# An fp4 feed-forward stage: rows a batch ahead, two row buffers, fillers, and its first inputs made in the stage before

### Which function is being tuned?

```python
def fp4_quant_dequant(x):                       # blocks of 16 along the last axis
    xb = x.reshape(shape[:-1] + (shape[-1] // 16, 16))
    scale = jnp.maximum(jnp.max(jnp.abs(xb), axis=-1, keepdims=True) / 6.0, 1e-12)
    idx = jnp.searchsorted(_MID, jnp.abs(xb / scale))
    return (_GRID[idx] * jnp.sign(xb / scale) * scale).reshape(shape)

def _L0_ffn_ref(x, w_gate, w_up, w_down):       # 128 -> 352 -> 128
    gate, y = fp4_linear(x, w_gate), fp4_linear(x, w_up)
    return fp4_linear(jax.nn.silu(gate) * y, w_down)
...
x = x + _L0_xattn_ref(_layernorm(x), ctx_768, ...)     # 16 heads, 4 batches of 512 rows
x = x + _L0_ffn_ref(_layernorm(x), ...)
x = x + _L1_xattn_ref(...)
x = x + _L1_ffn_ref(...)
```

### Which lines change?

In the attention's last batch, VectorE takes the statistics of batches 0 and 1 after the clamps of tiles 10 and 18, and ScalarE normalizes batch 0's rows after the exponential of tile 16. In its tail VectorE rounds those rows, GpSimd scales them after its power and shift of batches 1 and 2, TensorE turns the fp4 weights and ScalarE copies them out, and four filler matmuls follow the last product. In the fp4 stage every loop is unrolled. The hidden rows have two buffers; VectorE rounds the next batch's rows between the two gatings, rounds all four tiles in one pass (the last batch in two halves), and adds a batch later. TensorE makes the next batch's first two tiles, then ten fillers, before it goes on.

```diff
 # attend, GpSimd
-            for n, w4 in enumerate((w_gu[:].rearrange("p c d -> p (c d)"), w_dn[:])):
-                weight(n, w4)
-            on_pool_next(pool, range(B - 1))
+            weight(0, w_gu[:].rearrange("p c d -> p (c d)"))
+            on_pool_next(pool, [0])
+            weight(1, w_dn[:])
+            on_pool_next(pool, range(1, B - 1))
+            pool.wait_ge(xs_rounded, 1)
+            FourBits.scaled(nc.gpsimd, x_scale[:], xs[:], xq[:].rearrange("p t d -> p (t d)")).then_inc(xq_ready, 1)
+            pool.wait_ge(xq_ready, 1)
 # attend, TensorE, after the last batch
+            pe.wait_ge(ff_q, 1)
+            pe.wait_ge(probs_ready, B * N + 2)
+            for n in range(2 * FC):
+                last = nc.tensor.transpose(ps_s[:, n // FC, (n % FC) * FB:(n % FC + 1) * FB], w_gu[:, n, :], ident[0:FB, 0:FB])
+            last.then_inc(gu_psum, 1)
             pe.wait_ge(normed, B * 2 - 1)
             turn_sums(B - 1, 1)
+            pe.wait_ge(ff_q, 2)
+            pe.wait_ge(probs_clamped, B * N + 1)
+            for c in range(FC):
+                last = nc.tensor.transpose(ps_p[0:FB, 0, c * P:(c + 1) * P], w_dn[:, c * FB:(c + 1) * FB], ident[:])
+            last.then_inc(dn_psum, 1)
             turn_output(B - 1)
             output(B - 1)
+            keep_busy(nc, ident_b, ps_l[:], 4)
 # attend, ScalarE
+                    if not following and c == FIRST_ROWS + 6:
+                        moved_next(act, 0, xs[:].rearrange("p (t d) -> p t d", t=NT), x_res).then_inc(xs_ready, 1)
...
             lift(B - 1, 1)
+            act.wait_ge(gu_psum, 1)
+            nc.scalar.activation(guT[:], ps_s[:, :, 0:FFN], ACT.Copy).then_inc(gu_ready, 1)
+            act.wait_ge(dn_psum, 1)
+            nc.scalar.activation(dnT[:].rearrange("p c k -> p (c k)"), ps_p[0:FB, 0, :], ACT.Copy).then_inc(dn_ready, 1)
 # attend, VectorE
+                    if not following and c in (FIRST_ROWS, FIRST_ROWS + 8):
+                        statistics_next(v, ch, x_res, (c - FIRST_ROWS) // 8)
...
-            v.wait_ge(x_ready, B - 1)
-            for b in range(B - 2):
-                statistics_next(v, ch, x_res, b)
+            v.wait_ge(xs_ready, 1)
+            for k in range(5):
+                four.step(k, xs[:], 1)
             norm(B - 1, 1)
             guard(B - 1)
+            v.wait_ge(w_normed, 4)
+            for k in range(5, four.LAST - 1):
+                four.step(k, xs[:], 1)
+            four.step(four.LAST - 1, xs[:], 1).then_inc(xs_rounded, 1)
+            v.wait_ge(x_ready, B - 1)
             statistics_next(v, ch, x_res, B - 2)
             add(B - 1)
 # fp4_feed_forward, TensorE
-            inputs(0)
-            for t in range(NT):
-                widen(0, t)
-            narrow(0, FIRST)
-            with pe.Fori(0, B - 1) as b:
-                inputs(b + 1)
-                for t in FIRST:
-                    widen(b + 1, t)
-                narrow(b, SECOND)
-                for t in SECOND:
-                    widen(b + 1, t)
-                narrow(b + 1, FIRST)
-            narrow(B - 1, SECOND)
+            inputs(0)
+            for t in FIRST:
+                widen(0, t)
+            for b in range(B):
+                for t in SECOND:
+                    widen(b, t)
+                if b:
+                    for pair in (FIRST, SECOND):
+                        turn(b - 1, pair)
+                        narrow(b - 1, pair)
+                if b + 1 < B:
+                    inputs(b + 1)
+                    for t in FIRST:
+                        widen(b + 1, t)
+                    keep_busy(nc, ident_b, ps_x[:], 10)
+            for pair in (FIRST, SECOND):
+                turn(B - 1, pair)
+                narrow(B - 1, pair)
 # fp4_feed_forward, VectorE
+            def rounded(b):
+                v.wait_ge(h_ready, b * NT + NT)
+                if b:
+                    v.wait_ge(hq_ready, b * 2)
+                four.most(whole(h[b % 2]), 1, range(four.LAST - 1))
+                for k in range(2):
+                    four.ended(whole(h[b % 2]), slice(k * PAIR, (k + 1) * PAIR)).then_inc(h_rounded, 1)
...
-            with v.Fori(0, B - 1) as b:
-                ch.enter(b, 3 * (four.LAST - 1))
-                inputs(b + 1)
-                gated(b, SECOND)
-                narrow(b, SECOND)
-                gated(b + 1, FIRST)
-                narrow(b + 1, FIRST)
-                add(b)
-                ch.leave(B - 1)
-            gated(B - 1, SECOND)
-            narrow(B - 1, SECOND)
+            for b in range(B):
+                gated(b, FIRST)
+                if b + 1 < B:
+                    v.wait_ge(x_moved, b + 2)
+                    four.most(xs[:], 0, HEAD)
+                gated(b, SECOND)
+                if b + 1 < B:
+                    inputs(b + 1)
+                if b + 1 < B:
+                    rounded(b)
+                else:
+                    v.wait_ge(h_ready, B * NT)
+                    v.wait_ge(hq_ready, b * 2)
+                    for k in range(2):
+                        at = slice(k * PAIR, (k + 1) * PAIR)
+                        four.most(whole(h[b % 2])[:, at], 1 + k, range(four.LAST - 1))
+                        four.ended(whole(h[b % 2])[:, at], slice(0, PAIR)).then_inc(h_rounded, 1)
+                        if k == 0:
+                            add(b - 1)
+                if 0 < b < B - 1:
+                    add(b - 1)
```

More of the change, by code:

```diff
@@ L510, in step, with most, ended @@
         return ins
[L512 to L516, removed]
+    def most(self, src, kind, steps):
+        for k in steps:
+            assert k < self.LAST - 1
+            self.step(k, src, kind)
+    def ended(self, src, at):
+        self.ch.settle()
+        p = src.shape[0]
+        return self.nc.vector.tensor_tensor(src[:, at], src[:, at], self.big[0:p, at], ALU.subtract)
 def attend(nc, mem, keep, a):
@@ L523, in attend @@
     sb, psum, sem = mem.sb, mem.psum, mem.sem
-    on_pool_next, statistics_next, _ = keep["norm_ff"]
+    on_pool_next, statistics_next, moved_next = keep["norm_ff"]
+    guT, dnT, xs, xq, x_scale = (keep[n] for n in ("guT", "dnT", "xs", "xq", "x_scale"))
     w, neg_w, wT, half_w, mhalf_w, sel, sel_in = (keep[n] for n in ("w", "neg_w", "wT", "half_w", "mhalf_w", "sel", "sel_in"))
@@ L626, in attend @@
     w_scale = sb("w_scale", [P, 2 * FC * D // QB])
-    four = FourBits(nc, sb, None, 2 * FC * D, [w_scale])
+    four = FourBits(nc, sb, None, 2 * FC * D, [w_scale, x_scale])
+    gu_psum, dn_psum, gu_ready, dn_ready, xs_ready, xs_rounded, xq_ready = (
+        sem(n) for n in ("gu_psum", "dn_psum", "gu_ready", "dn_ready", "xs_ready", "xs_rounded", "xq_ready"))
+    FIRST_ROWS = 10
     four_big, four_inv = four.big, four.inv
@@ L1120, in _ @@
             batch(B - 1, False, False)
-            v.wait_ge(x_ready, B - 1)
-            for b in range(B - 2):
-                statistics_next(v, ch, x_res, b)
+            v.wait_ge(xs_ready, 1)
+            for k in range(5):
+                four.step(k, xs[:], 1)
             norm(B - 1, 1)
             guard(B - 1)
+            v.wait_ge(w_normed, 4)
[3 more added lines that the diff above has]
+            v.wait_ge(x_ready, B - 1)
             statistics_next(v, ch, x_res, B - 2)
             add(B - 1)
+            v.wait_ge(gu_ready, 1)
+            v.wait_ge(dn_ready, 1)
             v.wait_ge(x_ready, B)
@@ L1133, in fp4_feed_forward @@
 def fp4_feed_forward(nc, mem, keep, a):
-    x_res, ident, w_gu, w_dn = (keep[n] for n in ("x_res", "ident", "w_gu", "w_dn"))
+    x_res, ident, ident_b, w_gu, w_dn = (keep[n] for n in ("x_res", "ident", "ident_b", "w_gu", "w_dn"))
     sb, psum, sem = mem.sb, mem.psum, mem.sem
@@ L1139, in fp4_feed_forward @@
     on_pool_next, statistics_next, _ = keep["norm_bit"]
[L1140 to L1143, removed]
+    guT, dnT, xs, xq = (keep[n] for n in ("guT", "dnT", "xs", "xq"))
+    xqT = sb("xqT", [P, S])
+    h2, hq = sb("h", [P, 2, NT, FFN]), sb("hq", [P, NT, FFN])
+    h = [h2[:, n] for n in range(2)]
     sg, hqT = sb("sg", [P, 2, FFN]), sb("hqT", [FB, 2, FC, P])
@@ L1150, in fp4_feed_forward @@
     dve = sem("dve_f")
-    gu_psum, dn_psum, gu_ready, dn_ready = (sem(n) for n in ("gu_psum", "dn_psum", "gu_ready", "dn_ready"))
     xq_ready, xT_psum, xT_ready = sem("xq_ready"), sem("xT_psum"), sem("xT_ready")
@@ L1156, in fp4_feed_forward, with whole, scale_of @@
     FIRST, SECOND = (0, 1), (2, 3)
-    scales = [sb(n, [P, 2 * FFN // QB]) for n in ("x_scale", "h_scale0", "h_scale1")]
+    scales = [keep["x_scale"], sb("h_scale", [P, NT * FFN // QB])]
+    PAIR = 2 * FFN
+    scales.append(scales[1][:, PAIR // QB:])
+    def whole(x):
+        return x.rearrange("p t d -> p (t d)")
     def pair_of(x, pair):
         return x[:, pair[0]:pair[1] + 1, :].rearrange("p t d -> p (t d)")
+    def scale_of(pair):
+        return scales[1][:, pair[0] * FFN // QB:(pair[1] + 1) * FFN // QB]
     with nc.Block() as block:
```

(117 more changed lines are left out.)

### Where does the old version spend its time?

How to read it: one execution, slowest core, us unless ns; L and a number is a source line. 1 busy time by engine, 2 the same in 40 slices (tenths; PEclk the granted TensorE clock), 3 DMA queues, 4 the chain that set the end, 5 groups by cost and what they waited for, 6 DMA issues and landing times. The chain is left out here.

```text
span 607.9 us, 9115 instructions
## 1 busy us (share of the span) xinstructions
PE 447.6 (74%) x2555; PEld 298.8 (49%) x2568; DVE 408.3 (67%) x981; ACT 250.0 (41%) x562; POOL 179.7 (30%) x216
## 2 busy tenths in 40 slices
PE   3348777878888656796734598546997999999991
PEld 1125322333324234564523455124565899999961
DVE  5777587695877758789967466778684454554535
ACT  1134265656655231332253364470311545545420
POOL 4353562002023411112310200004005676675320
PEclk9986689999999957868756899656999999999996
DMA  7576800000000000000000000003941111111034
GB/s 205 92 131 128 119 1 2 3 1 3 0 8 7 2 1 0 1 1 0 1 0 0 1 1 1 0 0 98 352 105 32 43 47 46 44 43 34 20 86 126
DMA packets 34744, 27.10 MB, mean 45 GB/s; under 512 B 11213, under 2 KB 30232, under 8 KB 34710
## 3 DMA queue, kind: packets, MB, share of 16 engines
q1 hardware_dynamic: 31957, 21.98, 15.6%
q0 software_dynamic: 2752, 4.73, 2.8%
HBM read 20.25 MB, written 6.70 MB: 44 GB/s over the span
## 5 line engine op out<-in xcount | busy, mean ns | idle before, releaser
L2260 DVE TENSOR_TENSOR experts_hT<-experts_sg,experts_ps_u 128x512 f32<-128x512 f32 x39 | 26.8, 688 | 56.3 <-ACT experts_sg L2092 56.3
L2021 PE MATMUL experts_ps_g<-experts_xT,experts_c 128*128 128x128 f32 x312 | 60.5, 276 | 2.9 <-DVE experts_c L2253 1.6
L2022 PE MATMUL experts_ps_u<-experts_xT,experts_c 128*128 128x128 f32 x312 | 60.3, 275 | 0.0
L1917 POOL DMA_INDIRECT experts_x_in<-normal_tokens,experts_x_at x39 | 38.1, 976 | 50.8 <-DVE experts_x_at L2247 39.2
L950 ACT ACTIVATE attend_probs<-attend_ps_s 128x512 f32<-128x512 f32 x80 | 46.1, 595 | 13.5 <-PE attend_ps_s L776 8.7
L1922 POOL DMA_INDIRECT outputs_by_rank<-experts_y_sb,experts_y_at x39 | 39.2, 1006 | 36.1 <-ACT experts_y_sb L2097 21.3
L2021 PEld LDWEIGHTS experts_ps_g<-experts_xT,experts_c 128*128 128x128 f32 x312 | 47.3, 192 | 3.4 <-issue 1.8
L2022 PEld LDWEIGHTS experts_ps_u<-experts_xT,experts_c 128*128 128x128 f32 x312 | 47.4, 192 | 0.0
L927 ACT ACTIVATE attend_moved<-attend_ps_p 128x308 bf16<-128x308 f32 x71 | 29.5, 428 | 37.9 <-PE attend_ps_p L755 37.1
L2032 PE MATMUL experts_ps_y<-experts_c,experts_hT 128*128 128x128 f32 x312 | 43.2, 281 | 0.0
L755 PE MATMUL attend_ps_p<-att_ks,att_qs 96*128 (+1 forms) x112 | 34.2, 322 | 9.8 <-DVE attend_top L1003 6.4
(11 more groups left out here) (404 smaller groups left out, 1074.4 us busy)
## 6 DMA issues: line engine op xcount, KB each, us to landing
experts_w<-in_L_ffn_w_e SPq DMA_DIRECT2D x2, 2048.0 KB, 12.3
att_qs<-q_pieces SPq DMA_DIRECT2D x24, 128.0 KB, 6.8
experts_w<-in_L_ffn_w_e SPq DMA_DIRECT2D x8, 256.0 KB, 5.9
experts_back<-outputs_by_rank SPq DMA_DIRECT2D x8, 256.0 KB, 4.7
q_pieces<-project_qp SPq DMA_DIRECT2D x4, 384.0 KB, 6.1
all_x_res<-in_x SPq DMA_DIRECT2D x4, 256.0 KB, 3.7
normal_tokens<-experts_xn SPq DMA_DIRECT2D x4, 256.0 KB, 3.9
out<-all_x_res SPq DMA_DIRECT2D x4, 256.0 KB, 2.2
```

The lines of the kernel that those rows point to most:

```text
L1917: nc.gpsimd.indirect_dma_start(x_in[:, r, :], None, x_d, bass.IndirectOffsetOnAxis(ap=x_at[:, s:s + 1], axis=0)).then_inc(tile_in[r], 16)
L2021: nc.tensor.matmul(ps_g[:, r % 2, c * P:(c + 1) * P], c1[:, k, c * P:(c + 1) * P], xT[:, k, :], start=True, stop=True)
L2022: last = nc.tensor.matmul(ps_u[:, r % 2, c * P:(c + 1) * P], c3[:, k, c * P:(c + 1) * P], xT[:, k, :], start=True, stop=True)
L2260: nc.vector.tensor_tensor(hT[:, r % R, :], sg[:, r % R, :], ps_u[:, r % 2, :], ALU.mult).then_inc(h_ready, 1)
```

### How long did it take before?

| | |
|---|---|
| median of 3 runs | 610.24 us |
| profiled execution, its own time | 609.72 us |
| its span in the profile | 607.9 us |
| busy share of the span: TensorE, VectorE, ScalarE, GpSimd | 74%, 67%, 41%, 30% |
| attention's last add to x | 212.32 to 213.01 us |
| fp4 stage, first and last record | 213.52 to 306.92 us |
| VectorE busy from 227 to 246, 246 to 266, 266 to 285 us | 16.59, 16.64, 16.38 us |
| TensorE busy in the same stretches | 12.89, 16.26, 14.69 us |
| granted TensorE clock in them | 0.68, 0.76, 0.86 |

### What was expected?

The prediction took VectorE to set the fp4 stage's end. Loop 8.5 us plus start 3 us made 11.5 us, kept as 10 for returning waits: 600.0 us, range 596.0 to 605.5.

### Did it help?

New time over old: 0.9849, so faster.

The changed kernel takes 601.38 us (median, 598.84 to 602.62) against 610.49 us: 0.9849 of the time before, with a 95% interval of 0.9809 to 0.9888, about 9.1 us less. The profiled execution took 600.27 us, with a span of 598.4 us.

What follows compares the result with a forecast made beforehand.

Steps and rivals of the forecast that it cites:

- The fp4 stage's loop: VectorE's loop in the fp4 stage: about 8.5 us less, from shorter waits before the gating and fewer rounding instructions.
- the start: Way to the fp4 stage's first gating: about 3 us less, as the attention already makes the first scaled rows.
- A batch ahead, the products lie behind the long rounding: fp4 loop, VectorE's idle time before the gating: products made a batch ahead remove 5 to 6 us of it.
- only as a danger: TensorE with its fillers over 20 us a batch at the lower clock, attention 6 us longer: about 612 us; slower, 0.05.
- Rounding four tiles at once drops fixed cost: fp4 loop, VectorE's rounding: about 0.16 us an instruction, some seven fewer in each of three batches, 3 us.
- Now the attention makes those rows, and the stage's start gains 3 us: Attention's end and fp4 start: attention pays for the rows, TensorE turns them near 218 us instead of 221.9; about 3 us gained.
- the last clamp: Attention's last batch: the last clamp, once ending at 204.0 us, about 2.8 us later through added statistics and row scalings.
- the handover: Attention to fp4 stage: handed over near 218 us, not 213.5, after added rounding, statistics and row scaling.
- The loop's two terms: fp4 loop: 5 to 6 us of waiting gone before the gating, and 3 us of fixed rounding cost saved.
- the 1.5 us that I had held back for waits: Whole kernel: the summed gain of 11.5 us was cut to 10, as some waits would come back.

### Why the prediction came near, and where its reasons failed

The prediction was 600.0 us, the time 601.38. The fp4 stage's loop was forecast at -8.5 us and measured at -7.8; the way to its first gating, the start, at -3 us and measured at +0.3. The main cause of the gain lies in the loop: VectorE's instructions there, with the gaps between them, took 4.9 us less, and its waits for SiLU, after the first, 2.9 less. Rounding four tiles in one pass carries the first (4.35 us come back without it) and TensorE's ten fillers a batch the second (3.0 us come back without them).

**"A batch ahead, the products lie behind the long rounding" (5 to 6 us of waiting gone): failed, in mechanism and size.** Only 2.9 us went, and the order didn't take them: it moved them. With the loop's new order, unrolling and buffers but neither wide rounding nor fillers the kernel took 612.52 us, 0.5% more than before, and the waits rose from 6.9 to 9.7 us. Only the first two tiles of a batch lie behind the long rounding, and their waits did go. The other two are multiplied once the first are gated, and only five rounding steps cover them. TensorE's products for them took 5.06 us at the clock's lower level, 1.2 GHz, and 2.53 at the higher, 2.4 GHz. The ten fillers of each batch brought the granted clock from 0.88 and 0.90 to 1.00 in the stretches 242 to 260 and 260 to 277 us; with the fillers alone left out the kernel took 604.68 us, and its waits were 7.0 instead of 4.0 us. The prediction counted the fillers only as a danger. The Trainium skill ("TensorE: Matmul & The Clock Gate", "What's actually happening") says that the throttled clock is the default and activity releases it; the trace agrees, the fillers being the activity.

**"Rounding four tiles at once drops fixed cost" (3 us): right in kind, the term too small.** With the pass over four tiles alone taken apart into two, the loop grew by 4.35 us and the time came to 606.30 us. I took 0.16 us for each of 21 instructions; per instruction the loop shows 4.35 / 21 = 0.21 us. The duration holds 0.16 of it (1626 ns against 2 x 893); I left out the pause between instructions that wait on each other, about 0.04 us (one ended at 284.27 us before the change, the next began at 284.31). The Trainium skill ("Perfetto Trace Analysis", "Optimizing Scalar/DVE Operations") puts the access cost near 60 ns on SBUF, with a profiled latency of about twice that, and advises larger operations on a saturated engine; the advice held, and the 160 ns of duration measured here is what counts.

**"Now the attention makes those rows, and the stage's start gains 3 us": failed, the start lost 0.3 in the profiled execution.** The costs in the attention were forecast fairly: the last clamp 2.0 us later (forecast 2.8), the handover 5.5 us later (forecast 4.5), both from the same instruction of the last batch. By the forecast's own times, rows turned at 218 instead of 221.9, the gain was nearer 4 us than 3. What failed is the step in which TensorE turns the rows at the handover. It turned them 3.2 us after VectorE's first instruction there, because the token that releases it, GpSimd's first increment in the stage, stands in its queue behind the clearing of the attention's 46 semaphores, which ran there from 217.3 to 220.6 us. Without that wait the turn came 1.19 us after the rows were scaled instead of 4.47, and the kernel took 597.54 us; with the waits kept and the clearing moved to SyncE's queue the gap was 1.19 us too. What the start is worth also hangs on the clock. In two executions of kernels with this same start, in which the attention's tail ran at a granted 1.00 and 0.91 instead of 0.56, the way from the weights' reduction to the first gating was 1.2 to 1.6 us shorter than with the old start. With the attention's part undone and the new loop kept, the time was 602.67 us (0.9876 of before, 0.9837 to 0.9915), 1.3 us more than with the change, within the intervals.

**That the total came near was partly luck.** The loop's two terms erred against each other, one by 2 to 3 us too much, the other by over 1 too little. The start's missed 3.3 us are more than the 1.5 us that I had held back for waits. The pieces that the change touches come to 7.80 - 0.33 = 7.5 us; the other 2.0 of the 9.5 us between the two profiled spans lie in code that it leaves alone.

What stays open: whether fillers and wider rounding would gain as much in the old order was not tried, and why the same tail runs at one clock or the other is not known.

### What carries over to other kernels?

Work moved ahead of a stage boundary pays only if its consumer is really released there: look in every engine's queue for what stands before the releasing increment, bookkeeping included, and drop waits that the boundary already covers. A reordering that counts on products being ready needs their duration at the clock that the new order will have, and for every tile, not only the first ones; here that duration was 5.06 or 2.53 us, and ten fillers a batch repaid the order. On an engine that is full, one pass over twice the width is a gain that is easy to size: instructions saved times a measured fixed cost, gaps included (0.21 us here).

### What did the runs show of the hardware?

Clearing 46 semaphores from GpSimd's queue held it for about 3.3 us in the changed kernel: the first clear began at 217.3 us and the last at 220.6, each took 37 to 47 ns, and they began some 73 ns apart (3.3 / 45, an estimate). On SyncE's queue the same 46 ran from 219.2 to 221.7 us, some 56 ns apart by the same working.

The same code found the attention's tail at different clocks. From 203 to 213 us the changed kernel ran at a granted 0.56, the one without fillers, whose code differs only later, at 1.00:

```profile
203.00:213.00 10.00, 6.90 (x28) 4.57 (x25) 7.60 (x25) 2.55 (x4) 1.37 (x3) 0.56 0.00 0
```

```profile
203.00:213.00 10.00, 5.45 (x34) 3.57 (x34) 8.04 (x26) 2.55 (x4) 2.69 (x5) 1.00 0.00 0
```

From the weights' reduction to the attention's guard it took 209.89 - 176.24 = 33.65 us in the first and 207.32 - 175.25 = 32.07 in the second, so 1.6 us hang on where the clock stands. That is half of what the early start was forecast to gain, and a reason to compare pieces of traces rather than single times.
